# One attention and feed-forward layer: weight product in piece order over eight PSUM banks, Pool's loads one piece earlier, small loads moved

**Profile.** One profiled execution on the slowest core, in us unless ns is written; L12 is line 12 of the kernel. 1 busy time (PEld: TensorE's weight loads), 2 busy tenths in 40 slices (PEclk: granted clock), 3 DMA queues, 4 the chain that ended last, 5 costly groups with the idle time before them and its releaser, 6 DMA issues.

```text
span 349.7 us, 5620 instructions; the slowest of 8 cores (344.4 to 349.7 us)
## 1 busy us (share of the span) xinstructions
PE 305.2 (87%) x2032; PEld 150.5 (43%) x2032; DVE 136.9 (39%) x300; ACT 161.0 (46%) x362; POOL 12.4 (4%) x22
## 2 busy tenths in 40 slices
PE   0757999969999999999999999999999778989611
PEld 0213444423555555445454545445554344544310
DVE  0114434340000103446466657635644344455442
ACT  2322000001223141456777796778558537776761
POOL 0009300000000000000000000000000000000000
PEclk9989999996999999999999999999999899999855
DMA  6999999999500590000003123212321210111131
GB/s 97 322 250 189 161 148 156 166 162 165 90 2 0 153 314 20 0 0 2 0 3 120 61 62 121 104 61 80 120 87 58 100 59 4 60 62 62 60 121 60
DMA packets 15899, 33.73 MB, mean 96 GB/s; under 512 B 3264, under 2 KB 6464, under 8 KB 15872
## 3 DMA queue, kind: packets, MB, share of 16 engines
q1 hardware_dynamic: 8464, 23.34, 20.8%
q0 software_dynamic: 7408, 10.04, 19.8%
HBM read 35.02 MB, written 8.39 MB: 124 GB/s over the span
## 4 chain that ended last, share of the span: by engine, by line
PE 61%; DMA 17%; ACT 8%; issue 4%; DVE 3%; SPq 3%; POOL 2%; ACTq 0%; DVEq 0%; POOLq 0%
PE ps L479 16%; DMA wqT_sb<-wqT 13%; PE ps L495 12%; PE ps L522 11%; PE ps L285 9%; DMA P_sb<-xt 4%; PE ps L324 4%; ACT HT_sb L752 3%; ACT junk_sb L738 2%; PE ps L546 2%; PE ps L536 2%; SPq L431 2%; PE ps L337 1%; DVE xs_sb L664 1%; ACT junk_sb L725 1%
## 5 line engine op out<-in xcount | busy, mean ns | idle before, releaser
L222 PE MATMUL ps<-wv_sb,xT_sb 128*128 128x512 bf16 x256 | 59.4, 391 | 16.2 <-DVE xT_sb L354 15.9
L522 PE MATMUL ps<-V_sb,P_sb 128*128 128x512 bf16 x272 | 66.6, 391 | 1.9 <-DVE xs_sb L664 1.9
L752 ACT ACTIVATE HT_sb<-ps,b1x_sb,w1c_sb 128x128 bf16<-128x128 f32 x128 | 46.5, 470 | 36.3 <-PE ps L531 36.3
L479 PE MATMUL ps<-xT_sb,Kp_sb 128*128 128x512 bf16 (+3 forms) x320 | 62.1, 347 | 0.0
L222 PEld LDWEIGHTS ps<-wv_sb,xT_sb 128*128 128x128 bf16 x256 | 24.8, 100 | 49.9 <-issue 23.4
L495 PE MATMUL ps<-xT_sb,B_sb 128*128 128x512 bf16 x192 | 43.4, 379 | 0.0
L422 ACT ACTIVATE B_sb<-ps 128x1024 bf16<-128x1024 f32 x8 | 8.2, 1024 | 76.0 <-PE ps L285 76.0
L479 PEld LDWEIGHTS ps<-xT_sb,Kp_sb 128*128 128x128 bf16 x320 | 29.3, 98 | 28.1 <-issue 0.2
L522 PEld LDWEIGHTS ps<-V_sb,P_sb 128*128 128x128 bf16 x272 | 25.7, 100 | 33.2 <-issue 5.2
L592 DVE TENSOR_REDUCE nm_sb<-ps 128x1 f32<-128x1024 f32 (+7 forms) x24 | 21.9, 912 | 34.8 <-PE ps L479 22.4
L285 PE MATMUL ps<-wqT_sb,wkT_sb 128*128 128x512 bf16 x128 | 31.6, 404 | 3.5 <-DMA wqT_sb<-wqT 3.5
(11 more groups left out here) (90 smaller groups left out, 206.7 us busy)
## 6 DMA issues: line engine op xcount, KB each, us to landing
xs_sb<-x SPq DMA_DIRECT2D x16, 512.0 KB, 4.9
z<-xs_sb SPq DMA_DIRECT2D x16, 512.0 KB, 2.7
Kp_sb<-wv SPq DMA_DIRECT2D x8, 512.0 KB, 10.6
P_sb<-xt SPq DMA_DIRECT2D x8, 256.0 KB, 11.3
xT_sb<-xt POOLq DMA_DIRECT2D x2, 1024.0 KB, 18.8
wkT_sb<-wkT POOLq DMA_DIRECT2D x1, 2048.0 KB, 33.8
wqT_sb<-wqT POOLq DMA_DIRECT2D x1, 2048.0 KB, 45.4
P_sb<-wvT POOLq DMA_DIRECT2D x1, 2048.0 KB, 58.4
```

Of the source, the lines that this page charges most:

```text
L222: return t.matmul(ps[:, k * 1024 + vt * 512:k * 1024 + vt * 512 + 512], xT[:, kc * T + tt * 128:kc * T + tt * 128 + 128], wv[:, kc * D + v ...
L479: ins = t.matmul(ps[:, BASE[k] + s0:BASE[k] + s0 + sw], Kp[:, kc * T + jc * 128:kc * T + jc * 128 + 128], xT[:, kc * T + i0 + s0:kc * T + ...
L522: ins = t.matmul(ps[:, k * 1024 + vt * 512:k * 1024 + vt * 512 + 512], P[:, o:o + 128], V[:, jc * VS + vt * 512:jc * VS + vt * 512 + 512], ...
L752: a.activation(HT[:, (it % 2) * D + k * 128:(it % 2) * D + (k + 1) * 128], st_ps, AF.Relu, bias=b1x[:, k:k + 1], scale=w1c[:, k:k + 1]).th ...
```

**Starting point.**

| what | before |
|---|---|
| time, median of the runs | 352.94 us (lowest 352.26) |
| profiled execution: its time, and the span of its slowest core | 351.48 us, 349.7 us |
| spans of the eight cores | 344.4 to 349.7 us |
| PE busy | 305.2 us (87%) |
| ACT, DVE, POOL busy | 161.0, 136.9, 12.4 us |
| chain that ended last: PE, DMA | 61%, 17% |
| chain, by line | PE L479 16%, DMA wqT 13%, PE L495 12%, PE L522 11%, PE L285 9%, DMA of x into P 4% |

**Reference program.**

```python
# x: [8, 2048, 1024], all float32
queries, keys, values = x @ Wq + bq, x @ Wk + bk, x @ Wv + bv
logits = einsum('bik,bjk->bij', queries, keys)
logits = where(j > i, -inf, logits)              # causal
probs = softmax(logits, axis=1) / sqrt(1024)     # over the queries i
x = layernorm(x + (x + probs @ values))
s = x @ Win + bin_                               # 1024 -> 64
h = relu(s[..., None] * W1 + b1)                 # 64 x 16
g = einsum('btmh,mh->btm', h, W2) + b2
x = layernorm(x + (x + g @ Wout + bout))
```

**Modification.** Wk^T and Wq^T are loaded in eight pieces each, alternately, with a semaphore for each piece. The weight product takes blocks 0 to 3 together, in all four bank pairs, over pieces 0 to 5 in the order of the pieces; then pieces 6 and 7 for each of the four blocks; then blocks 4 to 7 one after another as before. The bias products of all eight blocks stand behind blocks 4 to 7, two of each block behind each. The bank pairs of the stage after it are renumbered to fit. Pool starts its queue after piece 4 of the first x block instead of piece 5. SP issues the load of Win and four small tables only when the second x block (sX1) has landed; before, they went out right behind the first block.

```diff
@@ semaphores @@
+    sWk = [sem(f"sWk{k}") for k in range(8)]
+    sWq = [sem(f"sWq{k}") for k in range(8)]
@@ banks @@
-    VWP = (2 * 1024, 2 * 1024 + 512, BANK6 + 256)
+    VWP = (1024, 1024 + 512, BANK6 + 256)
+    BP = (3, 2, 0, 1, 2, 0, 1, 2)
+    KP = (0, 1, 2, 0)
@@ gpsimd @@
-            g.wait_ge(sX0[5], 16)
+            g.wait_ge(sX0[4], 16)
...
-            g.dma_start(out=wkT[:, :].rearrange("p (c o) -> p c o", c=NDC),
-                        in_=wkT_h.rearrange("(c p) o -> p c o", p=128)).then_inc(sWk, 16)
-            g.dma_start(out=wqT[:, :].rearrange("p (c o) -> p c o", c=NDC),
-                        in_=wqT_h.rearrange("(c p) o -> p c o", p=128)).then_inc(sWq, 16)
+            for kc in range(NDC):
+                g.dma_start(out=wkT[:, kc * D:(kc + 1) * D],
+                            in_=wkT_h[kc * 128:(kc + 1) * 128, :]).then_inc(sWk[kc], 16)
+                g.dma_start(out=wqT[:, kc * D:(kc + 1) * D],
+                            in_=wqT_h[kc * 128:(kc + 1) * 128, :]).then_inc(sWq[kc], 16)
@@ tensor @@
-            t.wait_ge(sWk, 16)
-            t.wait_ge(sWq, 16)
             t.wait_ge(sCst, 48)
+
+            def bmm(dc, h, kc):
+                o = BP[dc] * 1024 + h * 512
+                return t.matmul(ps[:, o:o + 512],
+                                wkT[:, kc * D + dc * 128:kc * D + dc * 128 + 128],
+                                wqT[:, kc * D + h * 512:kc * D + h * 512 + 512],
+                                start=(kc == 0), stop=(kc == 7))
+
             t.wait_ge(vWc, 1)
-            for dc in range(NDC):
-                k = (8 + dc) % 3
-                if dc < 3:
-                    t.wait_ge(vV, 14 + dc)
-                else:
-                    t.wait_ge(aB, dc - 2)
...
+            for kc in range(6):
+                t.wait_ge(sWk[kc], 16)
+                t.wait_ge(sWq[kc], 16)
+                for dc in range(4):
+                    if kc == 0 and dc >= 1:
+                        t.wait_ge(vV, 13 + dc)
+                    for h in range(2):
+                        bmm(dc, h, kc)
+            t.wait_ge(sWk[6], 16)
+            t.wait_ge(sWq[6], 16)
+            t.wait_ge(sWk[7], 16)
+            t.wait_ge(sWq[7], 16)
+            for dc in range(4):
+                for h in range(2):
+                    for kc in (6, 7):
+                        ins = bmm(dc, h, kc)
+                ins.then_inc(pB, 1)
+            for dc in range(4, NDC):
+                t.wait_ge(aB, (2, 3, 4, 5)[dc - 4])
                 for h in range(2):
                     for kc in range(NDC):
...
+                        ins = bmm(dc, h, kc)
                 ins.then_inc(pB, 1)
...
+                for d2 in (2 * dc - 8, 2 * dc - 7):
...
@@ tensor, first Kp blocks; scalar: the same bank pairs, BP and KP @@
-                k = (1, 2, 0, 1)[u]
+                k = KP[u]
...
-        emptied[0] = (aK, 6)
-        emptied[1] = (aK, 8)
-        emptied[2] = (vVw, 4)
+        emptied[0] = (aK, 8)
+        emptied[1] = (vVw, 4)
+        emptied[2] = (aK, 6)
@@ sync @@
+            s.wait_ge(sX1[3], 16)
             s.dma_start(out=winf.rearrange("p (c m) -> p c m", c=NDC),
                         in_=win_h.rearrange("(c p) m -> p c m", p=128)).then_inc(sWin, 16)
             s.dma_start(out=w1c[:, :], in_=w1c_h).then_inc(sFb, 16)
```

More of the change, by code:

```diff
@@ L156, in build_nc @@
     sX1 = [sem(f"sX1_{k}") for k in range(4)]
-    sX2, sX3, sWk, sWq, sBv, sWvT = sem("sX2"), sem("sX3"), sem("sWk"), sem("sWq"), sem("sBv"), sem("sWvT")
+    sX2, sX3, sBv, sWvT = sem("sX2"), sem("sX3"), sem("sBv"), sem("sWvT")
+    sWk = [sem(f"sWk{k}") for k in range(8)]
+    sWq = [sem(f"sWq{k}") for k in range(8)]
     sCst, sFfn, sFb, sWin, sZst = sem("sCst"), sem("sFfn"), sem("sFb"), sem("sWin"), sem("sZst")
@@ L289, in _ @@
-                ins.then_inc(pB, 1)
[L290 to L297, removed]
+                        ins = bmm(dc, h, kc)
@@ new lines, in _ @@
+                ins.then_inc(pB, 1)
+                for d2 in (2 * dc - 8, 2 * dc - 7):
+                    for kc in range(NDC):
+                        t.matmul(ps[:, wp + d2:wp + d2 + 1],
+                                 wqT[:, kc * D + d2 * 128:kc * D + d2 * 128 + 128],
+                                 bk[:, kc:kc + 1], start=(kc == 0), stop=(kc == 7))
+                    for kc in range(NDC):
+                        t.matmul(ps[:, up + d2:up + d2 + 1],
+                                 wkT[:, kc * D + d2 * 128:kc * D + d2 * 128 + 128],
+                                 bq[:, kc:kc + 1], start=(kc == 0), stop=(kc == 7))
@@ L421, in _ @@
                 a.wait_ge(pB, dc + 1)
-                a.activation(B[:, dc * D:(dc + 1) * D], pair((8 + dc) % 3),
+                a.activation(B[:, dc * D:(dc + 1) * D], pair(BP[dc]),
                              AF.Identity).then_inc(aB, 1)
@@ L425, in _ @@
             for u in range(4):
-                k_evac(a, u, (1, 2, 0, 1)[u])
+                k_evac(a, u, KP[u])
         @block.sync
```

**After the run.** Slower: a run takes 0.9% more time than it did.

The changed kernel takes 355.74 us, median of seven runs, against 352.51 us for the kernel before in as many runs on the same chip: 1.009 times as long, 95% interval 1.0062 to 1.0117. Now and then an execution of any kernel is slower as a whole (one of the seven of the kernel before took 382.6 us); the ratios leave such executions out, the medians do not. The profiled execution took 356.03 us, with spans of 345.5 to 354.5 us over the eight cores; the slowest core of both profiled executions is core 3, at 349.7 us before and 354.5 us after.

A forecast was written before the change was run, and what follows sets the result against it. The prediction took TensorE to bound the kernel except for one hole before the weight product. Gaining 6.2 us there, less 1 us for Pool and nothing for Win, gave a net gain near 5 us: 347.5 us, 80% range 344.5 to 352.0.

The forecast's parts named there:

- The weight product: Between V and the first Kp block: starting when V ends removes 3.5 us of waiting and 2.7 us of low clock, 6.2 us less.
- Pool's earlier start: At the last pieces of the first x block: Pool begins 3.4 us earlier and its traffic meets them; 1 us allowed as loss.
- The late Win: In V, before VectorE evacuates tiles 4 and 5: landing within 10 us free, 16.6 us stalls about 5 us; likeliest case subtracts nothing.
- the strongest way to a slower kernel: In V: Win takes 16.6 us, TensorE stalls 5 us, pays 2.7 us low clock, first block 2 us late; 9.7 against 6.2, 356.5 us.

**Why the prediction was wrong.**

**The main cause.** The change as a whole is slower (355.74 against 352.51 us) because the small loads were put behind the second x block. VectorE takes Win in program order ahead of the evacuations of tiles 4 and 5. On the slowest core Win was asked for at 39.0 us and landed 14.9 us later; TensorE waited 5.4 us for the evacuations held behind it and then lost 3.0 us more at a granted clock down to 0.50. With that one wait taken out again the changed kernel took 348.8 us, 0.983 of the kernel before on the same chip; put alone into the kernel before, on another chip, it made 355.01 us into 359.04 us. With Win still late but cast behind those evacuations the kernel took 348.65 us, so the order on VectorE is what turns a late load into a loss.

**The forecast** was 347.5 us, in a range of 344.5 to 352.0, from 352.94 us and a net gain near 5 us, the sum of 6.2 us gained in the weight product and 1 us lost to Pool's earlier start.

**The weight product: right.** It was said that by pieces the product starts when V ends, and that the wait of 3.5 us and the low clock behind it, 2.7 us, both go. From V's end to the first Kp block the slowest core gained 6.0 us, and with the new order alone the kernel took 347.4 us against 354.69 us. That is 7.3 us, more than the 6.2; no trace of the kernel before was taken on that chip, so where the rest comes from is not shown. The page's core did flatter the change: over the eight cores of the kernel before, the wait in front of the product was 0.2 to 3.5 us, and the low clock followed on that core alone. From V's end to the first Kp block the other seven took 33.3 to 35.8 us before, and all eight take 33.3 to 33.5 us after. As the time is that of the slowest core, its figure was the one to use here.

**Pool's earlier start: right in kind, too small.** 1 us was allowed. On the slowest core the last pieces of the first block started 1.7 us later, and the 80 matmuls from there on took 18.78 us where the rate of the later ones (20.88 us for 96) gives 17.4 us: another 1.4 us of low clock (0.66 from 30 to 35 us) behind a wait of 3.0 us. With the small loads early again, Pool early or late made 1.7 us at the start of the weight product (median of the cores) and 348.8 or 347.4 us, four runs each on one chip that do not overlap. So by the kernel's time the term is 1.4 us.

**The late Win: this step failed.** The mechanism and the deadline were named: VectorE takes Win ahead of tiles 4 and 5, and TensorE wants their banks after 64 matmuls. TensorE stopped exactly there, at 50.3 us where near 48 was forecast, and Win was asked for at 39.0 us where near 36 was. A landing of 16.6 us, a stall of 5 us and a low clock behind it were written down as the strongest way to a slower kernel, with 356.5 us, 0.8 us above what came. But a landing within 10 us was thought likelier, no reason was given for it, and the likeliest sum took nothing off. No row of this load gave such a landing: in the kernel before Win landed 15.8 to 17.4 us after its issue on all eight cores. At the new place it landed after 13.8 to 16.8 us, and where the sum had nothing the slowest core lost 5.4 us of waiting and 3.0 us of low clock. With 16.6 us the terms were 6.2 gained and 1 + 5 + 2.7 lost, which is a loss of 2.5 us; measured were 3.2 us. The rest of the sum held: with the small loads early again the kernel gained 5.9 us on its chip, where a net gain near 5 us was forecast.

That the old duration comes so near the new one is in part luck. The DMA engines were about as full at the old place (on the slowest core a busy share of 0.95 to 1.01 from 10 to 30 us), but with the loads of SP's own queue, Win standing behind them: the last piece of the first block was cast at 29.0 us, and Win landed at 29.8 us. The queues of the kernel before on that core, 13 to 30 us (q1 is SP's, q0 Pool's; packets, MB, share of 16 engines):

```profile
q1 hardware_dynamic: 2841, 4.28, 88.5%
q0 software_dynamic: 105, 0.20, 8.0%
```

At the new place, 36 to 60 us, the shares were 10.9% for SP's queue and 98.9% for Pool's, and from 44 to 50 us the two moved 927 and 925 packets: there Win, in its 1024 small packets, waited for Pool's.

**Adding up the slowest core.** 1.7 + 1.4 + 5.4 + 3.0 = 11.5 us lost in V. In the kernel before 0.7 us of this was there too: from the last pieces of the first block on, 112 matmuls ran from 29.76 to 54.80 us, 25.0 us, where the later rate gives 24.4. So V ended 10.8 us later. With 6.0 us gained behind it the span grew by 4.8 us.

**What to carry to other kernels.**

When a load is moved, find who takes it, what stands behind it in that engine's program order, and when the next engine wants that: the slack is the distance from the new issue to that moment. Set against it the landing that a trace shows for this load, under the traffic of the new place if any trace has that, and not a better one. Where it does not fit, move the taking instruction behind the ready work, or lay the data out in longer rows; here either gave the gain of the rest back.

**What the runs showed that was not expected.**

The same 256 KB, asked for at the same point beside the same full Pool queue, landed in a median of 15.2 us as 1024 rows of 256 B and in 7.4 us as 128 rows of 2 KB. And asked for early, at 12 to 14 us, Win landed 15.8 to 17.6 us later on fifteen of the sixteen cores of the two kernels in which Pool waited for piece 5 (22.9 us on the other), but 25.4 to 29.4 us later on all eight when Pool started a piece sooner; it came at 38 to 42 us, still ahead of the evacuations that stand behind it.

Two delays do not add. In the kernel with the late Win alone, TensorE waited up to 9.0 us in V, but the old wait for the weights vanished with it, so that kernel lost 4.0 us and not 9 (359.04 against 355.01 us).
